# Two of GpSimd's four layer-norm operations moved to VectorE and ScalarE in a fused attention and expert block

**Trace summary.** How to read it: one execution, slowest core, us unless ns; L and a number is a source line. 1 busy time by engine, 2 the same in 40 slices (tenths; PEclk the granted TensorE clock), 3 DMA queues, 4 the chain that set the end, 5 groups by cost and what they waited for, 6 DMA issues and landing times.

```text
span 331.7 us, 11573 instructions
## 1 busy us (share of the span) xinstructions
PE 297.2 (90%) x3635; PEld 232.1 (70%) x3635; DVE 268.9 (81%) x848; ACT 189.4 (57%) x615; POOL 211.7 (64%) x352
## 2 busy tenths in 40 slices
PE   1689797999999999999999999787699999999990
PEld 0445465778777777777777776666589999998980
DVE  6458899899999999999999999788567777777750
ACT  0635354777787878777787775664244444444420
POOL 7538435668888788888888878566214444444442
PEclk9999787999999999999999999995779999999997
DMA  5998755696889786976758572000312222222200
GB/s 150 170 154 228 109 105 104 106 167 122 155 164 174 147 167 141 176 132 121 121 102 139 86 128 39 17 19 28 101 52 62 72 64 65 65 60 73 59 17 0
DMA packets 89417, 34.50 MB, mean 104 GB/s; under 512 B 70600, under 2 KB 86362, under 8 KB 89360
## 3 DMA queue, kind: packets, MB, share of 16 engines
q1 hardware_dynamic: 85152, 28.43, 46.8%
q0 software_dynamic: 2336, 4.47, 4.7%
q10 hardware_dynamic: 1872, 0.87, 1.1%
HBM read 28.80 MB, written 5.41 MB: 103 GB/s over the span
## 4 chain that ended last, share of the span: by engine, by line
PE 77%; DVE 8%; POOL 6%; issue 4%; DMA 1%; POOLq 1%; ACT 1%; SPq 0%; DVEq 0%
PE bank L1366 13%; PE score_ps L1115 11%; PE scoreT_ps L1183 8%; PE bank L1124 5%; PE bank L1234 4%; PE scoreT_ps L1185 4%; PE bank L1169 2%; PE bank L1240 2%; PE bank L1235 2%; PE bank L1201 2%; PE bank L1139 2%; PE bank L1155 2%; PE bank L1364 2%; PE scoreT_ps L1351 2%; DVE score L830 1%
## 5 line engine op out<-in xcount | busy, mean ns | idle before, releaser
L481 POOL TENSOR_TENSOR bias_m<-bias_in,ffn_tiles 128x1024 f32<-128x1024 f32 x32 | 75.6, 2363 | 5.9 <-DMA bias_in<-in_fside_Bx16xSxS_dram 5.2
L522 POOL DMA_INDIRECT out_dram<-ffn_tiles,tile_in x39 | 37.9, 972 | 52.5 <-DVE ffn_tiles L1078 50.0
L1115 PE MATMUL score_ps<-kblk,qT 32*64 32x256 f32 x512 | 46.0, 431 | 6.4 <-DVE score L830 5.8
L1183 PE MATMUL scoreT_ps<-ident,score 128*128 128x128 f32 x256 | 48.9, 285 | 0.4 <-issue 0.4
L1185 PE MATMUL scoreT_ps<-maxT,pick 128*128 128x128 bf16 x256 | 46.5, 222 | 0.0
L1366 PE MATMUL bank<-w2T,ffn_tiles 128*128 x312 | 45.5, 289 | 0.0
L470 POOL DMA_INDIRECT routed_rows<-row_out,dest x32 | 33.1, 1034 | 18.1 <-issue 14.0
L626 ACT ACTIVATE probT<-scoreT_ps 128x1024 f32<-128x1024 f32 x32 | 32.8, 1024 | 17.2 <-PE scoreT_ps L1185 17.2
L1183 PEld LDWEIGHTS scoreT_ps<-ident,score 128*128 128x128 f32 x256 | 36.7, 144 | 4.6 <-issue 0.7
L1366 PEld LDWEIGHTS bank<-w2T,ffn_tiles 128*128 128x128 f32 x312 | 38.1, 192 | 2.7
L830 DVE SCALAR_TENSOR_TENSOR score<-bias_m,score_ps 128x1024 f32<-128x1024 f32 x32 | 38.7, 1208 | 0.1
(11 more groups left out here) (214 smaller groups left out, 798.8 us busy)
## 6 DMA issues: line engine op xcount, KB each, us to landing
bias_in<-in_fside_Bx16xSxS_dram SPq DMA_DIRECT2D x64, 256.0 KB, 4.6
tile_in<-routed_rows SPq DMA_DIRECT2D x39, 68.0 KB, 1.9
ctx_in<-in_ctx_dram SPq DMA_DIRECT2D x32, 64.0 KB, 4.3
w1raw<-in_L_ffn_W_dram SPq DMA_DIRECT2D x8, 256.0 KB, 4.2
w2raw<-in_L_ffn_W_dram SPq DMA_DIRECT2D x8, 256.0 KB, 4.0
out_dram<-ffn_tiles,tile_in POOLq DMA_INDIRECT x39, 2.3
x_all<-in_x_dram SPq DMA_DIRECT2D x2, 256.0 KB, 5.0
ffn_tiles<-in_mask_BxS_bf_dram ACTq DMA_DIRECT2D x1, 512.0 KB, 5.7
```

The costliest lines, as they stand in the source:

```text
L481: nc.gpsimd.tensor_tensor(bias_m[:, b], bias_in[:, b], masks[:, p:p + 1, :].to_broadcast([P, H, T]), ALU.add).then_inc(s("bias_masked"), 1)
L522: nc.gpsimd.indirect_dma_start(out=out_rows, out_offset=bass.IndirectOffsetOnAxis(ap=tile_in[:, buf, W_ID:W_ID + 1].bitcast(U32), axis=0), ...
L1115: last = mm(score_ps[tok, odd, G * low:G * low + G, :], qT[r, b, tok], kblk[r, b, :, tok], start=True, stop=True)
L1183: mm(o, score[:, b, 2 * r:2 * r + 2, :].rearrange("p h s -> p (h s)"), ident[:], is_transpose=True, start=True, stop=False, skip_group_che ...
```

**Old kernel.**

- median of 3 runs: 331.0 us (330.18 to 332.11)
- profiled execution: its own time: 333.29 us
- its span in the profile: 331.7 us
- busy, of the span: TensorE (PE): 297.2 us (90%)
- VectorE (DVE): 268.9 us (81%)
- GpSimd (POOL): 211.7 us (64%)
- ScalarE (ACT): 189.4 us (57%)
- mean TensorE clock granted: 0.952 of full speed
- chain that ended last, by engine: PE 77%, DVE 8%, POOL 6%

**Reference program.**

```python
# x, ctx_1024: (64, 64, 128); fside: (64, 16, 64, 64); 16 heads of 8; 8 experts of 512
x = x + tanh(g_xattn) * attention(layernorm(x), ctx, ctx, bias=2 * fside, attn_mask)
x = x + tanh(g_ffn) * ffn(layernorm(x))

def _layernorm(x, axis=-1, eps=1e-05):
    m = jnp.mean(x, axis=axis, keepdims=True)
    v = jnp.var(x, axis=axis, keepdims=True)
    return (x - m) / jnp.sqrt(v + eps)

# ffn: each token goes to the one expert with the largest logit
logits = xf @ Wr.T + br
expert_idx = jnp.argmax(logits, axis=-1)
h = relu(einsum('td,efd->etf', xf, W1) + b1[:, None, :])
y = einsum('etf,edf->etd', h, W2) + b2[:, None, :]
out = y[expert_idx, jnp.arange(xf.shape[0])]
```

**Change tried.** In the pipeline's `roots`, GpSimd no longer makes variance plus epsilon nor minus the mean. VectorE makes the first, as a `tensor_scalar` just ahead of `kblk` in the step before; ScalarE makes the second, as an `Identity` with scale -1 at the end of its step before. GpSimd waits for both by semaphores and keeps the power and the last product. `first_roots`, for the first four tiles, stays as it was. The statistics of tiles 4 to 7 move from behind VectorE's step 2 to ahead of `kblk` in that step.

```diff
--- before.py
+++ after.py
@@ -250,6 +250,17 @@
                 steps(i, 0, TB)
             steps(NT // TB - 1, 0, TB + 1)
 
+        def normed(n, slot):
+
+            p, q = n - 6, n + 1
+            parts = [slot * ROW_W + W_MEAN] * live(p) + [VB * ROW_W + 4 * q] * (VB <= q < NP)
+            if not parts:
+                return None
+            first = parts[0]
+            mean, var, rs = (norms[:, first + c:parts[-1] + c + 1:max(1, parts[-1] - first)] for c in range(3))
+            shift = shifts[:, slot, (0 if live(p) else 1):(2 if q < NP else 1)]
+            return mean, var, rs, shift, slice(0, len(parts))
+
         def mask_part(part):
 
             return (0, 4, 14, 22, NP)[part:part + 2]
@@ -420,24 +431,14 @@
 
             def roots(n, slot):
 
-                p, q = n - 6, n + 1
-                parts = [slot * ROW_W + W_MEAN] * live(p) + [VB * ROW_W + 4 * q] * (VB <= q < NP)
-                if not parts:
+                cols = normed(n, slot)
+                if not cols:
                     return
-                first, wide = parts[0], len(parts)
-                mean, var, rs = (norms[:, first + c:parts[-1] + c + 1:max(1, parts[-1] - first)] for c in range(3))
-                cols = slice(0, wide)
-                shift = shifts[:, slot, (0 if live(p) else 1):(2 if q < NP else 1)]
-                if live(p):
-                    wait(pool, "ln2_meanvar", p + 1)
+                rs, shift, ones = cols[2], cols[3], cols[4]
+                if live(n - 6):
                     wait(pool, "row_set", n - 9)
-                if q < NP:
-                    wait(pool, "ln1_meanvar", q + 1)
-                    wait(pool, "xn_set", n - 2)
-                nc.gpsimd.tensor_tensor(rs, var, eps[:, cols], ALU.add).then_inc(s("ln_var"), 1)
-                nc.gpsimd.tensor_tensor(shift, mean, minus[:, cols], ALU.mult).then_inc(s("ln_minus"), 1)
                 wait(pool, "ln_var", n - 2)
-                nc.gpsimd.tensor_tensor(rs, rs, power[:, cols], ALU.pow).then_inc(s("ln_pow"), 1)
+                nc.gpsimd.tensor_tensor(rs, rs, power[:, ones], ALU.pow).then_inc(s("ln_pow"), 1)
                 wait(pool, "ln_minus", n - 2)
                 wait(pool, "ln_pow", n - 2)
                 nc.gpsimd.tensor_tensor(shift, shift, rs, ALU.mult).then_inc(s("ln_rstd"), 1)
@@ -653,6 +654,14 @@
                     wait(act, f"scat{slot}", 16 // VB * (p - slot))
                     nc.scalar.copy(row_out[:, slot, 0:W_ID], row[:, slot, 0:W_ID]).then_inc(s("row_set"), 1)
                     nc.scalar.copy(row_out[:, slot, W_ID:W_ID + 1].bitcast(I32), at(tok_id, p)).then_inc(s("id_set"), 1)
+                cols = normed(n + 1, (phase - 5) % VB)
+                if cols:
+                    if live(n - 5):
+                        act.wait_ge(s("ln2_meanvar"), n - 4)
+                    if n + 2 < NP:
+                        act.wait_ge(s("ln1_meanvar"), n + 3)
+                    wait(act, "ln_rstd", n - 5)
+                    nc.scalar.activation(cols[3], cols[0], ACT.Identity, scale=-1.0).then_inc(s("ln_minus"), 1)
 
             def keep_weights(w):
 
@@ -926,6 +935,15 @@
                     wait(dve, "onehot_set", p + 1)
                     wait(dve, "seen_set", p)
                     v.tensor_tensor(seen[:, 1 - b], seen[:, b], onehot[:, b], ALU.add).then_inc(s("seen_set"), 1)
+                if n == 2:
+                    token_statistics(4, 8)
+                cols = normed(n + 1, (phase - 5) % VB)
+                if cols:
+                    if live(n - 5):
+                        dve.wait_ge(s("ln2_meanvar"), n - 4)
+                    if n + 2 < NP:
+                        dve.wait_ge(s("ln1_meanvar"), n + 3)
+                    v.tensor_scalar(cols[2], cols[1], LN_EPS, None, ALU.add).then_inc(s("ln_var"), 1)
                 if live(n):
                     b0 = par
 
@@ -1006,8 +1024,6 @@
                 if n == 2:
                     setup_late()
                 step(n, phase)
-                if n == 2:
-                    token_statistics(4, 8)
                 if 3 <= n < 9:
                     token_statistics(2 * n + 2, 2 * n + 4)
                 if 9 <= n < 21:
```

**Forecast.** The prediction took GpSimd to bound the pipeline at 5.84 us a step; 0.07 us more a step, 1.5 us over about 22 steps, plus 0.2 us for the moved statistics, gave 332.7 us, range 329.6 to 334.6.

**Effect.** Change in run time: +2.1%.

The changed kernel takes 337.78 us (median of 4 runs, 337.23 to 339.65) against 331.14 us before (4 runs, 330.18 to 332.11). The ratio is 1.021, with a 95% interval of 1.0161 to 1.026: slower by about 6.6 us, outside the range of the prediction. TensorE's granted clock was 1.00 of full speed, its level of 2.4 GHz, from 82 to 204 us in the profiles of both kernels.

A forecast was written before the change was run, and what follows sets the result against it.

The forecast's parts named there:

- GpSimd paces the step: Mid-pipeline: GpSimd repeats every 5.84 us with no wait for another engine, so it sets the pace.
- the ring: Each step's closed chain: mask addition, ranked, seen, VectorE's addition, power, scatter, next mask addition; it loses the 0.3 us saving again.
- a slowdown: Whole kernel: slower by over 0.5%, chance 0.47.
- the size of the hand-over: From the end of VectorE's addition to GpSimd's power, each step: 0.05 to 0.1 us.
- 22 paced steps: Mid-pipeline: about 22 steps paced by GpSimd, each longer by about 0.07 us, 1.5 us in all.
- The prospect on the other side: If VectorE's addition comes earlier, TensorE wins back 0.14 us a step, 3 us over 22 steps, giving 328 us.

**Why the prediction found the mechanism and missed the size.**

- **The main cause.** The changed kernel is slower by 2.1% (337.78 against 331.14 us) because GpSimd's power operation, which makes the reciprocal roots, now waits in every step for an addition that VectorE makes late. That addition stands behind `ranked`, a small routing operation that VectorE can't finish before GpSimd's mask addition ends, so the saving on GpSimd turns into a wait of 0.48 us, and the step grows from 5.84 to 6.01 us. With the addition moved ahead of `ranked`, and the same work on every engine, the kernel took 333.26 us (1.0036 of before, interval 1.0005 to 1.0066), and with the addition back on GpSimd 332.74 us (1.0028). With minus the mean put back on GpSimd, and only VectorE's addition kept, it took 336.86 us (1.0139).

- **Right: GpSimd paces the step, and the saving is lost in the ring.** The prediction read from the timeline that GpSimd repeats at 5.84 us without a wait for another engine, that `ranked` ends with the mask addition, and that a power behind `ranked` could not start sooner than before. It gave a slowdown its largest chance, 0.47. After the change `ranked` ended 0.04 us behind the mask addition and the addition ended 0.78 us behind it, where the prediction had put it at 0.79. The minus on ScalarE was ready in time, as it said: GpSimd waited for it in none of the 21 paced steps. `Ranked` took 0.79 us when it came during the mask addition and 0.21 us when it came behind it. The Trainium skill, page "SBUF — State Buffer", section "Who interferes with whom", says that a VectorE instruction with two SBUF inputs contends with a GpSimd instruction that reads SBUF, that the lock is exclusive, and that the order of issue decides which of the two blocks. The traces agree: `ranked` has two inputs in SBUF and issued second.

- **Wrong, the step that failed: the size of the hand-over.** The prediction took 0.05 to 0.1 us from the end of VectorE's addition to the power, with no row behind it, and so 0.07 us more a step, 1.5 us in all. The measured hand-over was 0.17 us, the step grew by 0.17 us, and 21 steps cost 3.6 us. The extra 0.09 us came from the place of the wait: GpSimd awaited VectorE's signal in an instruction of its own ahead of the power, since the power has four waits. With the three other waits moved up and nothing else changed, the hand-over was 0.08 us, the step 5.94 us and the time 336.07 us (1.0121, interval 1.0072 to 1.0171). The Trainium skill, page "Perfetto Trace Analysis", section "Identifying Dependency Chains", says that instructions which wait on several engines may have wait instructions put in front of them; the built program showed two here, and the price of the one that held VectorE's signal is the 0.09 us of these runs. This step accounts for 2.1 of the 5.1 us by which the time lies above the forecast 332.7.

- **Left out: the drain.** The prediction counted 22 paced steps (21 were measured) and put the end of the pipeline, in which the last tiles run out, at nothing. From the last mask addition to the last scatter the kernel takes 28.85 us instead of 28.04. In the three other kernels that kept VectorE's addition, one with it ahead of `ranked`, this stretch took 28.75 to 29.15 us; in the three with the addition on GpSimd, 27.95 to 28.04. So the addition costs some 0.8 us there, wherever it stands.

- **Half right: what the removed operations were worth.** The prediction took about 0.3 us of GpSimd a step for the two, and for the two together that holds: with VectorE's addition made early, the power started 2.80 us behind the start of the mask addition instead of 3.15. It does not divide between them: minus the mean ran in the time in which the power waited for the addition anyway, and with minus alone taken off GpSimd the step went from 5.84 to 5.82 us. The prospect on the other side, 3 us won if the addition came early, was too large: the 21 steps took 121.66 us, 0.9 us less than before. From 150 to 200 us TensorE won back its 0.14 us in each step as predicted (0.35 to 0.36 us before and 0.22 us then, for the transposes behind `kblk`), but the step fell only to 5.75 us, and seven earlier steps, in which VectorE also makes statistics, took 5.85 us or more.

- **Left open.** Steps and drain make 4.4 of the 6.6 us. The two profiled executions can't place the rest, as they differ by 3.9 us only: behind the last scatter the changed kernel took 0.5 us more, and ahead of the 11th mask addition 1.0 us less. The start differed from profile to profile, whatever the change (the 11th mask addition began between 81.0 and 83.2 us). Moving the statistics of step 2 alone gave 1.0018 of before (interval 0.9983 to 1.0052), so a part of the rest may be theirs, which is not shown.

**What to carry to other kernels.**

Before moving a small operation off the engine that sets the pace, follow what will release its consumer: if the new producer is itself held by the pacing engine, directly or by a shared resource, the saving turns into a wait and the hand-over is added to every step. Place the moved operation ahead of whatever the pacing engine holds up, and let the consumer's own instruction await the signal that comes last. Value an operation by how far its removal moves the start of the next one, not by its busy time: minus the mean showed 0.19 us and, taken off alone, was worth 0.02. And when one engine is freed, look for the next that it will wait for: with the addition early, GpSimd waited for ScalarE's minus in 14 of 21 steps.

**What the runs showed of the hardware.**

- A wait on GpSimd that stood in an instruction of its own took 0.17 us from the end of VectorE's operation to the start of the waiting one; the same wait on the operation itself took 0.08 us, whether GpSimd had been idle for 0.39 us or for 0.18.
- GpSimd's addition on 128 x 2 elements, which shows 0.19 us, kept a dependent one on the same engine back for 0.27 us, start to start. An independent operation, minus the mean, fitted in between for 0.02 us.
- `Ranked`, a VectorE operation on 128 x 8 elements with two SBUF inputs, took 0.21 us just behind GpSimd's mask addition of 2.38 us, and 0.79 us when it came during one; there it ended 0.03 us behind that addition.
